# Sliding-window self-attention: two key tiles of a query merged by a predicated copy in PSUM

## The chip, the cores and the metric

The kernel runs on one core of a Trainium2 chip. A core has TensorE (matrix products and transposes, results into PSUM), VectorE, ScalarE, GpSimd (no access to PSUM) and queues that start DMAs. The engines run side by side and wait for one another through semaphores. The metric is the device time of one execution in microseconds. Three runs of the kernel before took 1294.59, 1294.94 and 1297.86 us; their median is 1294.94 us.

## What is computed

The program is one decoder layer on x of shape (4, 256, 256): self-attention, cross-attention, and a mixture of experts, each followed by the residual sum and a layer norm. The change touches self-attention alone, which is, cut down:

```python
q, k = rope(q), rope(k)                    # 32 query heads of 64, 8 key/value heads, T = 256
logits = einsum("bqhmd,bkhd->bhmqk", q, k) * SM_SCALE
mask = (j > i) | (j <= i - 128)            # causal, window of 128
logits = where(mask, -inf, logits)
m = max(logits); e = exp(logits - m)
w = e / (sum(e) + exp(sinks - m))          # one sink logit per head
out = einsum("bhmqk,bkhd->bqhmd", w, v) @ out_w.T + out_b
```

With tiles of 128 rows, queries of tile 0 see the keys j <= i of tile 0. A query i of tile 1 sees the keys j > i of tile 0 and the keys j <= i of tile 1: for each column j of the tile exactly one of the two.

## The kernel before

`self_attention` loops over the four batches. In a batch, 12 jobs (`JOBS`: six chunks of 512 columns by two query tiles) project x to keys, queries and values: TensorE multiplies (line 305), VectorE adds the bias (lines 400 and, for the values, 411), GpSimd and VectorE apply the rope (lines 454, 405, 353), TensorE transposes the keys and queries (line 243) and ScalarE copies them out of PSUM (lines 505, 507).

The heads are taken in 16 halves h of two heads each, and each half runs through these steps:

- `scores(h)` on TensorE: for both heads the mask enters the PSUM tile `score` as a product of the identity with the bf16 mask (line 254, 384 columns); the products of queries and keys (line 258) accumulate on it, 128 columns for query tile 0 and 256 for query tile 1. `score` has two slots, h % 2, of one bank per head, so `scores(h)` waits for the exponentials of h-2.
- `maxima(h)` on VectorE (line 359): two reductions, over 256 and over 512 values per partition, and for every second h the sink sum (line 363).
- `exponentials(h)` on ScalarE (line 520): two of 128 and two of 256 columns, each with its sum.
- `denominators` on VectorE (lines 370, 375), once for two halves, and on GpSimd two products that normalise (line 472).
- `turn_probs(h)` on TensorE (line 270): six transposes into the two banks of `turn`, after `copy_probs(h-1)` has freed them.
- `copy_probs(h)` on VectorE (line 382): one copy of 768 columns to `probsT`.
- `weigh_values(pair)` on TensorE for every four halves (line 281): the product with the values; ScalarE copies the result (line 533), and TensorE projects it (line 292) into `score`'s slot 0.

Every engine works through a list in an order written by hand. With a lag of four, step s handles the scores and maxima of half s and the turned probabilities of half s-4. Steps 0 to 4 run within jobs 7 to 11 (`FIRST` is 7), steps 5 to 19 after them. In step s TensorE takes scores(s), then at s = 8, 12 and 16 the product with the values, then turn_probs(s-4); VectorE takes maxima(s), denominators, copy_probs(s-4); ScalarE takes exponentials(s) and at s = 8, 12 and 16 the copies of the outputs. ScalarE's list begins, once, with the casts of identity and mask to bf16 (lines 494, 495), after a wait for the late DMAs. The next batch's third job starts once the layer norm's VectorE work lets its first bias sum run.

Of the kernel before, what the change touches and what calls it, by code (L numbers as in the profile page):

```python
# [65 lines left out]
def window_masks():  # L66

    i = np.arange(P)[:, None]
    j = np.arange(P)[None, :]
    diag = np.where(j > i, NEG, 0.0)  # L70
    behind = np.where(j <= i, NEG, 0.0)
    return np.concatenate([diag, behind, diag], 1).astype(np.float32)
# [7 lines left out]
def self_attention(nc, dram, keep):  # L80
# [12 lines left out]
    KEYS = P + 2 * P  # L93
    SPANS = ((0, P), (P, KEYS))
# [3 lines left out]
    with ExitStack() as ctx:  # L98
# [16 lines left out]
        masks = keep.x[:, 0:2, :].rearrange("p t d -> p (t d)")[:, 0:KEYS]  # L115
        masks_bf = sb("masks_bf", [P, KEYS], BF16)
        ident_bf = sb("ident_bf1", [P, P], BF16)
# [38 lines left out]
        consts_cast = sem("consts_cast")  # L156
# [12 lines left out]
        probs_copied = sem("probs_copied")  # L169
        score_done = sem("score_done")  # L170
# [22 lines left out]

        block = ctx.enter_context(nc.Block())

        @block.sync
        def _(sp):
# [10 lines left out]
            sp.dma_start(masks, dram["masks"]).then_inc(late_in, 16)  # L208
# [15 lines left out]
        def _(pe):  # L224
            for s in (proj_done, turn_done, probs_turned, score_done, pv_done, out_done):
                pe.sem_inc(s, 1)
            with pe.Fori(0, B) as b:
                def turn_qk(i):
# [3 lines left out]
                    for part in range(2 if c == Q_CHUNKS else 1):  # L232
                        f = fills_through(i) - 1 - (c == Q_CHUNKS) + part
                        if f < 2:
                            pe.wait_ge(probs_copied, at(b, N_HALVES, 0))
                        else:
                            pe.wait_ge(turn_copied, at(b, T_FILLS, f - 1))
# [8 lines left out]
                def scores(h):  # L246
# [27 lines left out]
                def weigh_values(pair):  # L274

                    pe.wait_ge(probs_copied, at(b, N_HALVES, 4 * (pair + 1)))
                    if pair:
                        pe.wait_ge(oT_copied, at(b, N_GROUPS, 2 * pair))
# [19 lines left out]
                for j, (q, c) in enumerate(JOBS):  # L298
# [12 lines left out]
                    if j == FIRST:  # L311
                        pe.wait_ge(consts_cast, 2)
# [21 lines left out]
        def _(dve):  # L334
            for s in (y_ready, cos_done, roped_ready, probs_copied, negm_ready, sink_arg_ready, den_ready,
                      rden_ready, z_ready, stats_ready, mv_ready, var_ready):
                dve.sem_inc(s, 1)
            dve.wait_ge(consts_in, 16 * N_CONSTS)
            with dve.Fori(0, B) as b:
# [14 lines left out]

                def maxima(h):
                    g, two = h // 2, slice(h % 2 * HEADS_H, (h % 2 + 1) * HEADS_H)
                    dve.wait_ge(score_done, at(b, N_HALVES, h + 1))
                    for q, (lo, hi) in enumerate(SPANS):
                        nc.vector.tensor_reduce(negm[:, g % 3, q, two], score[:, h % 2, :, lo:hi], AX_X, ALU.max, negate=True)\  # L359
                          .then_inc(negm_ready, 1)  # L360
                    if h % 2:
                        dve.wait_ge(negm_ready, at(b, 2 * N_HALVES, 2 * h + 2))
# [14 lines left out]
                def copy_probs(h):  # L377
                    g, lo = h // 2, h % 2 * HEADS_H * P
                    dve.wait_ge(probs_turned, at(b, N_HALVES, h + 1))
                    if h % 2 == 0 and g >= 3:  # L380
                        dve.wait_ge(pv_done, at(b, N_PAIR, (g - 3) // 2 + 1))
                    nc.vector.tensor_copy(  # L382
                        probsT[:, g % 3, :, lo:lo + HEADS_H * P].rearrange("p u (s t) -> p s u t", s=HEADS_H),
                        turn[:, :, 0:KEYS].rearrange("p s (u t) -> p s u t", u=3)).then_inc(probs_copied, 1)

                def half_step(step):

                    if step < N_HALVES:
                        maxima(step)
                    if step >= 2 and step % 2 == 0 and step // 2 <= N_GROUPS:  # L390
                        denominators(step // 2 - 1)
                    if step >= LAG:
# [1882 lines left out]
```

## Time and profile before

| What | Value |
|---|---|
| Median of three runs | 1294.94 us |
| Time of the profiled execution | 1297.55 us |
| Span of the profiled execution | 1295.7 us |
| TensorE busy | 1173.1 us, 91% of the span |
| VectorE busy | 921.4 us, 71% |
| ScalarE busy | 644.8 us, 50% |
| GpSimd busy | 444.1 us, 34% |
| Mean granted TensorE clock | 0.98 |
| Self-attention | about the first 385 us of the span |

The profile is of one execution. Busy shares are averages over the three stages, which have different limits. An instruction's row gives when it started, how long it took, and, in brackets, how long its engine had been idle before it and what ended that. On one engine an instruction starts a little before the one ahead of it has ended, so the time it takes in a sequence is the distance of starts. Times with a batch number are of the second batch (batch 1) unless said otherwise.

### The profile page before, as it was taken

How to read it: one execution, taken by the hardware profiler on the slowest of the kernel's cores; microseconds unless marked ns; L12 is line 12 of the kernel's file. 1: busy time of each engine (PE TensorE's matmuls, PEld its weight loads, DVE VectorE, ACT ScalarE, POOL GpSimd, SP SyncE). 2: the span in 40 equal slices, each digit the busy share in tenths (PEclk: the TensorE clock that was granted, in tenths of full speed). 3: DMA queues.
4: the chain of work that ended last, by engine and by line, in shares of the span. 5: the costliest groups of instructions: out<-in, count | busy, mean ns of one | idle time of the engine just before them, and what ended most of it. 6: DMA issues, size and time to landing. Idle time of an engine off the chain costs nothing.

```text
span 1295.7 us, 24647 instructions
## 1 busy us (share of the span) xinstructions
PE 1173.1 (91%) x7948; PEld 746.0 (58%) x7948; DVE 921.4 (71%) x1820; ACT 644.8 (50%) x1541; POOL 444.1 (34%) x586
## 2 busy tenths in 40 slices
PE   5989989999977889986998979989899999999997
PEld 2554555564556634564445644466344788888885
DVE  4856848839737878586785768677786777777776
ACT  1641632722724756683666836676576333333331
POOL 3745636627624600251003500044000243443343
PEclk9999999999997989998999989999899999999999
DMA  8000000000100010001000010000101333333311
GB/s 334 10 9 1 8 8 0 16 0 0 46 0 1 2 52 2 1 2 53 2 1 2 1 54 2 2 2 1 39 2 44 119 117 109 114 113 113 114 56 47
DMA packets 24372, 51.81 MB, mean 40 GB/s; under 512 B 4168, under 2 KB 8202, under 8 KB 24140
## 3 DMA queue, kind: packets, MB, share of 16 engines
q1 hardware_dynamic: 21788, 40.72, 9.8%
q10 hardware_dynamic: 2480, 9.77, 1.9%
q8 instruction: 57, 0.93, 0.3%
q14 instruction: 47, 0.39, 0.1%
HBM read 49.16 MB, written 1.32 MB: 39 GB/s over the span
## 4 chain that ended last, share of the span: by engine, by line
PE 51%; issue 8%; DVE 5%; ACT 3%; POOL 2%; DVEq 0%; ACTq 0%; POOLq 0%
PE outs L1497 8%; PE xscore L1477 8%; PE wide L755 7%; PE wide L1444 6%; PE wide L781 4%; PE outs L755 3%; PE xturn L755 3%; PE xscore L781 3%; PE wide L1344 3%; PE wide L1375 2%; ACT probs L2076 2%; PE xscore L1344 1%; DVE mx_part L1772 1%; DVE qTx L1797 1%; ACT kTx L2025 1%
## 5 line engine op out<-in xcount | busy, mean ns | idle before, releaser
L2076 ACT ACTIVATE probs<-xscore 128x512 f32<-128x512 f32 (+1 forms) x416 | 225.1, 593 | 118.9 <-PE xscore L1477 116.7
L1772 DVE TENSOR_REDUCE mx_part<-wide 128x1 f32<-128x448 f32 x352 | 197.9, 616 | 22.7 <-PE wide L1444 21.8
L1022 POOL TENSOR_TENSOR act_w<-prod,mix_w 128x512 f32<-128x512 f32 x66 | 107.0, 1622 | 183.5 <-DVE prod L926 177.9
L1477 PE MATMUL xscore<-qTx,kTx 128*128 128x256 bf16 (+1 forms) x832 | 137.6, 283 | 23.7 <-DVE qTx L1797 13.7
L1497 PE MATMUL outs<-probs,v 128*32 128x256 f32 (+2 forms) x1792 | 144.2, 396 | 0.1
L520 ACT ACTIVATE probs<-score,negm 128x128 f32<-128x128 f32 (+1 forms) x256 | 104.1, 418 | 59.2 <-DVE negm L359 59.2
L1477 PEld LDWEIGHTS xscore<-qTx,kTx 128*128 128x128 bf16 (+1 forms) x832 | 64.1, 100 | 120.3 <-ACT probs L2076 79.5
L472 POOL TENSOR_TENSOR probs<-probs,rden 128x256 f32<-128x256 f32 (+1 forms) x128 | 103.6, 839 | 58.7 <-DVE rden L375 58.7
L1444 PE MATMUL wide<-kTx,qT 128*128 128x448 bf16 (+1 forms) x448 | 108.4, 343 | 2.3 <-ACT v L2066 1.9
L305 PE MATMUL proj<-shared,xT 128*128 128x512 f32 x192 | 95.5, 626 | 11.0 <-DMA b_qkv<-in_qkv_b 9.3
L454 POOL TENSOR_TENSOR y_sin<-hT,sin 128x256 f32<-128x256 f32 x80 | 90.7, 1156 | 40.8 <-DVE hT L400 40.8
L755 PE MATMUL wide<-h_parts,w_parts 128*128 128x512 f32 x420 | 103.6, 394 | 0.5 <-DVE gated L918 0.5
L382 DVE COPY probsT<-turn 128x768 f32<-128x768 f32 x64 | 60.4, 944 | 60.2 <-PE turn L270 60.2
L755 PEld LDWEIGHTS wide<-h_parts,w_parts 128*128 128x128 f32 x420 | 78.4, 188 | 19.3 <-issue 1.3
L1344 PE MATMUL wide<-w_kv,ctxT 128*128 128x256 f32 (+1 forms) x272 | 73.6, 396 | 5.9 <-DVEq L1650 5.9
L1497 PEld LDWEIGHTS outs<-probs,v 128*32 128x32 f32 (+2 forms) x1792 | 35.4, 108 | 67.4 <-issue 34.7
L1375 PE MATMUL wide<-ident_bf,k_stack 128*128 128x128 bf16 (+1 forms) x832 | 56.1, 220 | 19.0 <-POOL k_stack L1956 12.4
L1922 POOL MEMSET q_stack<- 128x192 bf16 x4 | 1.0, 258 | 209.6 <-PE xturn L1461 209.6
L1079 ACT ACTIVATE th<-wide 128x512 f32<-128x512 f32 x35 | 20.9, 598 | 100.7 <-PE wide L755 100.7
L1772 DVE TENSOR_REDUCE mx<-wide 128x1 f32<-128x257 f32 x96 | 36.2, 419 | 48.2 <-PE wide L1444 40.3
L359 DVE TENSOR_REDUCE negm<-score 128x2 f32<-128x256 f32 (+1 forms) x128 | 64.9, 547 | 7.7 <-PE score L258 6.3
L918 DVE SCALAR_TENSOR_TENSOR gated<-th,wide 128x512 f32<-128x512 f32 x35 | 24.1, 688 | 61.3 <-ACT th L1079 61.3
(196 smaller groups left out, 2283.9 us busy)
## 6 DMA issues: line engine op xcount, KB each, us to landing
mix_w<-mix_rows SPq DMA_DIRECT2D x66, 256.0 KB, 3.3
weights<-in_pairs SPq DMA_DIRECT2D x33, 384.0 KB, 3.1
ctxT<-in_ctxT SPq DMA_DIRECT2D x3, 1601.0 KB, 6.9
shared<-in_qkv_wT ACTq DMA_DIRECT2D x3, 1024.0 KB, 10.0
w_out<-in_out_wT ACTq DMA_DIRECT2D x1, 2048.0 KB, 19.3
ctxT<-in_ctxT ACTq DMA_DIRECT2D x1, 1601.0 KB, 20.7
b_qkv<-in_qkv_b ACTq DMA_DIRECT2D x3, 512.0 KB, 11.0
xT<-in_xT SPq DMA_DIRECT2D x4, 256.0 KB, 2.7
```

Of the source, the lines that this page charges most:

```text
L305: mm = nc.tensor.matmul(proj[j % 2][:, :], xT[:, k, q * P:(q + 1) * P], w_qkv[:, k, c * CHUNK:(c + 1) * CHUNK], start=(k == 0), stop=(k == ...
L454: op = nc.gpsimd.tensor_tensor(y_sin[:, i % 3, :].rearrange("p (h d) -> p h d", d=DH)[:, :, lo:lo + DH // 2], y[:, i % 3, :].rearrange("p ...
L472: op = nc.gpsimd.tensor_tensor(p, p, rden[:, g % 3, q, two].unsqueeze(2).broadcast_to([P, HEADS_H, hi - lo]), ALU.mult)
L520: op = nc.scalar.activation(probs[:, h % PROB_SLOTS, side, lo:hi], score[:, h % 2, side, lo:hi], ACT.Exp, bias=negm[:, g % 3, q, m:m + 1], ...
L755: mm = nc.tensor.matmul(bank[:, :], self.w_parts[slot][:, w, lo:lo + P], self.h_parts[c][:, h, k, :], start=(k == 0 and i == 0), stop=(k = ...
L1022: self.nc.gpsimd.tensor_tensor(self.act_w[:, par, :], self.prod[:, par, :], self.mix[c][:, slot, :], ALU.mult)\
L1344: mm = nc.tensor.matmul(out[0:n, 0:D], keys, w, start=(i == 0), stop=(i == len(parts) - 1))
L1444: nc.tensor.matmul(max_bank(g, i)[:, 0:cols], qT0[:, h, q * P:(q + 1) * P], kT[:, h, lo:lo + cols], start=True, stop=True).then_inc(wide_d ...
L1477: mm = nc.tensor.matmul(score[pair][0:n, e * T:(e + 1) * T], kT[:, g * GH + j, t * P:t * P + n], qT[:, g % 2, j, :], start=True, stop=True)
L1497: mm = nc.tensor.matmul(outs[32 * j:32 * j + V_COLS, side_, :], v1[0:rows, v_tile, g * GH + j, :], probs[0:rows, (slot + j // 2) % 6, j % ...
L1772: nc.vector.tensor_reduce(mx_part[:, q, e, c - 1:c] if c else mx[:, q, e, 0:1], max_bank(g, i)[:, 0:cols], AX_X, ALU.max).then_inc(mx_read ...
L2076: nc.scalar.activation(probs[0:n, m % 6, :, :].rearrange("p e t -> p (e t)"), score[pair][0:n, :], ACT.Exp).then_inc(exp_done, 1)
```

## The change

The masks leave TensorE. `scores` writes four blocks of 128 columns per head: the products of query tile 0 to block 0, of query tile 1 with key tile 0 to block 1, and of query tile 1 with key tile 1 to block 3. Block 2 holds -1e30 from a memset before the loop. On VectorE a new step `merge(h)` copies blocks 2 and 3 over blocks 0 and 1 where the integer mask `replaced` says so, and what follows works on 256 columns per head: one reduction over 512 values, four exponentials of 128 columns, one normalising product, four transposes. The transposes go to `turn` by block, so bank 0 holds block 0 of both heads, which ScalarE copies (`copy_first`), and bank 1 the merged square, which VectorE spreads to the two key tiles with one product with the 0/1 mask `sides`. VectorE's order in a step becomes merge(s), copy_probs(s-4), maxima(s), denominators; ScalarE's becomes copies of outputs, copy_first(s-4), exponentials(s). `turn_probs` and `weigh_values` wait for `first_copied` beside `probs_copied`. The casts of identity and mask on ScalarE go, one DMA of masks becomes two, and the late DMAs are waited for by VectorE at job 7 and by GpSimd.

```diff
-    return np.concatenate([diag, behind, diag], 1).astype(np.float32)
+    return np.concatenate([j > i, j <= i], 1)
...
-    KEYS = P + 2 * P
-    SPANS = ((0, P), (P, KEYS))
+    KEYS = QT * P
...
+        def key_blocks(held, side, q):
+            blocks = score[:, held, side, :].rearrange("p (u k) -> p u k", k=P)
+            return blocks[:, 0:1, :] if q == 0 else blocks[:, 1:CHUNK // P:2, :]
...
-            sp.dma_start(masks, dram["masks"]).then_inc(late_in, 16)
+            sp.dma_start(replaced[:, :], dram["replaced"]).then_inc(late_in, 16)
+            sp.dma_start(sides[:, :, :], dram["sides"].rearrange("p (u t) -> p u t", u=2)).then_inc(late_in, 16)
...
-                    for side in range(HEADS_H):
-                        nc.tensor.matmul(score[:, held, side, 0:KEYS], ident_bf[:, :], masks_bf[:, :], start=True, stop=False)
-                    for q, (lo, hi) in enumerate(SPANS):
+                    for q in range(QT):
                         for side in range(HEADS_H):
                             r = slice(side * DH, (side + 1) * DH)
-                            mm = nc.tensor.matmul(score[:, held, side, lo:hi], qT[r, h, q * P:(q + 1) * P],
-                                                  kT[r, g, 0:hi - lo], start=False, stop=(q == 1))
+                            keys = kT[r, g, 0:(q + 1) * P].rearrange("p (u k) -> p u k", k=P)
+                            mm = nc.tensor.matmul(key_blocks(held, side, q), qT[r, h, q * P:(q + 1) * P], keys,
+                                                  start=True, stop=True)
...
                     pe.wait_ge(probs_copied, at(b, N_HALVES, h))
-                    for side in range(HEADS_H):
-                        for u in range(3):
-                            mm = nc.tensor.transpose(turn[:, side, u * P:(u + 1) * P],
+                    pe.wait_ge(first_copied, at(b, N_HALVES, h))
+                    for u in range(QT):
+                        for side in range(HEADS_H):
+                            mm = nc.tensor.transpose(turn[:, u, side * P:(side + 1) * P],
                                                      probs[:, h % PROB_SLOTS, side, u * P:(u + 1) * P], keep.ident[:, :])
...
+            nc.vector.memset(score[:, :, :, 2 * P:3 * P], NEG).then_inc(never_set, 1)
...
+                def merge(h):
+                    dve.wait_ge(score_done, at(b, N_HALVES, h + 1))
+                    dve.sem_inc(keep.passed, 1)
+                    nc.vector.copy_predicated(score[:, h % 2, :, 0:KEYS], replaced[:, :].unsqueeze(1).broadcast_to([P, HEADS_H, KEYS]),
+                                              score[:, h % 2, :, KEYS:2 * KEYS]).then_inc(merged, 1)
...
-                    dve.wait_ge(score_done, at(b, N_HALVES, h + 1))
-                    for q, (lo, hi) in enumerate(SPANS):
-                        nc.vector.tensor_reduce(negm[:, g % 3, q, two], score[:, h % 2, :, lo:hi], AX_X, ALU.max, negate=True)\
-                          .then_inc(negm_ready, 1)
+                    dve.wait_ge(merged, at(b, N_HALVES, h + 1))
+                    nc.vector.tensor_reduce(negm[:, g % 3, :, two].rearrange("p q s -> p s q"),
+                                            score[:, h % 2, :, 0:KEYS].rearrange("p s (q k) -> p s q k", k=P), AX_X, ALU.max,
+                                            negate=True).then_inc(negm_ready, 1)
...
-                    nc.vector.tensor_copy(
-                        probsT[:, g % 3, :, lo:lo + HEADS_H * P].rearrange("p u (s t) -> p s u t", s=HEADS_H),
-                        turn[:, :, 0:KEYS].rearrange("p s (u t) -> p s u t", u=3)).then_inc(probs_copied, 1)
+                    nc.vector.tensor_tensor(probsT[:, g % 3, 1:3, columns].rearrange("p u (s t) -> p u s t", s=HEADS_H),
+                                            turn[:, 1, 0:HEADS_H * P].rearrange("p (s t) -> p s t", s=HEADS_H).unsqueeze(1).broadcast_to([P, 2, HEADS_H, P]),
+                                            sides[:, :, :].unsqueeze(2).broadcast_to([P, 2, HEADS_H, P]), ALU.mult)\
+                      .then_inc(probs_copied, 1)
...
                     if step < N_HALVES:
+                        merge(step)
+                    if step >= LAG:
+                        copy_probs(step - LAG)
+                    if step < N_HALVES:
                         maxima(step)
                     if step >= 2 and step % 2 == 0 and step // 2 <= N_GROUPS:
                         denominators(step // 2 - 1)
-                    if step >= LAG:
-                        copy_probs(step - LAG)
...
-            act.wait_ge(consts_in, 16 * N_CONSTS)
-            act.wait_ge(late_in, 16 * 3)
-            nc.scalar.activation(ident_bf[:, :], keep.ident[:, :], ACT.Copy).then_inc(consts_cast, 1)
-            nc.scalar.activation(masks_bf[:, :], masks, ACT.Copy).then_inc(consts_cast, 1)
...
+                def copy_first(h):
+                    g, columns = h // 2, slice(h % 2 * HEADS_H * P, (h % 2 + 1) * HEADS_H * P)
+                    act.wait_ge(probs_turned, at(b, N_HALVES, h + 1))
...
+                    nc.scalar.activation(probsT[:, g % 3, 0, columns], turn[:, 0, 0:HEADS_H * P], ACT.Copy).then_inc(first_copied, 1)
...
-                for step in range(LAG + 1, STEPS):
-                    if step < N_HALVES:
-                        exponentials(step)
+                for step in range(LAG, STEPS):
                     h = step - LAG
                     if h >= 4 and h % 4 == 0:
                         copy_outputs(h // 4 - 1)
+                    copy_first(h)
+                    if LAG < step < N_HALVES:
+                        exponentials(step)
                 copy_outputs(N_PAIR - 1)
```

## Rows read from the trace of the kernel before

**Rows 1.** The page's part 1: busy us, share of the span and instructions by engine.

```profile
PE 1173.1 (91%) x7948; PEld 746.0 (58%) x7948; DVE 921.4 (71%) x1820; ACT 644.8 (50%) x1541; POOL 444.1 (34%) x586
```

**Rows 2.** Windows: stretch, length, busy us (PE PEld DVE ACT POOL), clock, DMA, GB/s.

```profile
142.00:176.00 34.00, 30.09 (x218) 17.53 (x218) 26.07 (x55) 24.45 (x112) 20.70 (x26) 1.00 0.05 15
```

**Rows 3.** Timeline, TensorE, batch 1: start, length (us), engine, line, operation, idle before.

```profile
138.16 0.49 PE L254 MATMUL score<-masks_bf,ident_bf 128*128 128x384 bf16 x2
...
141.69 0.49 PE L254 MATMUL score<-masks_bf,ident_bf 128*128 128x384 bf16 x2
...
142.11 0.93 PE L258 MATMUL score<-kT,qT 64*128 64x128 f32 x8
...
143.25 0.87 PE L270 MATMUL turn<-ident,probs 128*128 128x128 f32 x6 [0.22 <-ACT qT L507]
```

**Rows 4.** Timeline of batch 1, VectorE, in the job of 131.47 us.

```profile
131.47 0.68 DVE L400 TENSOR_TENSOR hT<-proj,b_qkv 128x512 f32<-128x512 f32 x1
...
132.67 1.22 DVE L405 TENSOR_TENSOR y_cos<-hT,cos 128x512 f32<-128x512 f32 x1
...
133.81 1.01 DVE L359 TENSOR_REDUCE negm<-score 128x2 f32<-128x256 f32 x2
...
134.85 0.17 DVE L363 TENSOR_TENSOR sink_arg<-negm,sinks 128x8 f32<-128x8 f32 x1
```

**Rows 5.** Timeline of batch 1, TensorE: three of the four products with the values.

```profile
152.00 2.79 PE L281 MATMUL proj<-probsT,v 128*64 128x512 f32 x12 [0.21 <-DVE probsT L382]
...
164.10 2.79 PE L281 MATMUL proj<-probsT,v 128*64 128x512 f32 x12 [0.90 <-DVE probsT L382]
...
175.54 2.80 PE L281 MATMUL proj<-probsT,v 128*64 128x512 f32 x12 [1.44 <-DVE probsT L382]
```

**Rows 6.** Timeline of batch 1, VectorE: copies of the turned probabilities.

```profile
155.64 0.96 DVE L382 COPY probsT<-turn 128x768 f32<-128x768 f32 x1 [2.46 <-PE turn L270]
...
174.47 0.94 DVE L382 COPY probsT<-turn 128x768 f32<-128x768 f32 x1
```

**Rows 7.** Groups by line and shape, count, busy us, mean ns; last: min/median/max.

```profile
L359 DVE TENSOR_REDUCE negm<-score 128x2 f32<-128x512 f32 x64 | 43.3, 677 | 0.0
...
L520 ACT ACTIVATE probs<-score,negm 128x128 f32<-128x128 f32 x128 | 45.8, 362 | 59.2 <-DVE negm L359 59.2
...
L411 DVE TENSOR_TENSOR v<-proj,b_qkv 128x512 f32<-128x512 f32 x8 | 5.4, 681 | 0.1
...
L2066 ACT ACTIVATE v<-wide x24: 365/392/411, 432.5 to 896.0; 128x256 f32<-128x256 f32 x24
```

**Rows 8.** Timeline of the start, batch 0, all engines.

```profile
18.82 1.09 PE L243 MATMUL turn<-ident,k_twice 128*128 128x128 f32 x8 [1.75 <-DVE k_twice L353]
...
19.75 1.88 PE L305 MATMUL proj<-shared,xT 128*128 128x512 f32 x4
...
20.94 1.28 ACT L494 ACT_TABLE_LOAD   x1 [20.94 <-DMA b_out<-in_out_b]
...
22.87 1.07 ACT L505 ACTIVATE kT<-turn 128x512 f32<-128x512 f32 x2
...
23.59 1.22 PE L243 MATMUL turn<-ident,k_twice 128*128 128x128 f32 x8 [1.96 <-ACT kT L505]
...
24.59 3.47 PE L305 MATMUL proj<-shared,xT 128*128 128x512 f32 x4
...
28.10 0.69 DVE L400 TENSOR_TENSOR hT<-proj,b_qkv 128x512 f32<-128x512 f32 x1 [2.95 <-PE proj L305]
```

**Rows 9.** Windows of batches 0 and 1, columns as in rows 2.

```profile
21.00:24.50 3.50, 1.54 (x10) 0.93 (x9) 3.48 (x5) 3.17 (x6) 3.33 (x3) 0.98 0.97 365
...
24.50:28.00 3.50, 3.50 (x7) 1.44 (x6) 0.65 (x1) 0.94 (x2) 1.23 (x2) 0.53 1.07 403
...
112.00:116.00 4.00, 2.13 (x12) 1.31 (x11) 3.43 (x4) 0.87 (x2) 2.90 (x3) 1.00 0.00 0
```

**Rows 10.** Timeline of batch 1, TensorE: the last turned probabilities.

```profile
188.59 0.85 PE L270 MATMUL turn<-ident,probs 128*128 128x128 f32 x6 [1.23 <-DVE probsT L382]
```

More of the change, by code:

```diff
@@ L92, in self_attention @@
     PROB_SLOTS = 6
-    KEYS = P + 2 * P
-    SPANS = ((0, P), (P, KEYS))
+    KEYS = QT * P
+    assert QT == 2 and WINDOW == P
     STEPS = N_HALVES + LAG
@@ L114, in self_attention @@
         sin = sb("sin", [P, QT, DH])
-        masks = keep.x[:, 0:2, :].rearrange("p t d -> p (t d)")[:, 0:KEYS]
-        masks_bf = sb("masks_bf", [P, KEYS], BF16)
-        ident_bf = sb("ident_bf1", [P, P], BF16)
+        replaced = sb("replaced", [P, KEYS], I32)
+        sides = sb("sides", [P, 2, P])
         half_power = sb("half_power1", [P, 1])
@@ L169, in self_attention @@
         probs_copied = sem("probs_copied")
+        first_copied = sem("first_copied")
         score_done = sem("score_done")
@@ L469, in _ @@
                     pool.wait_ge(rden_ready, at(b, N_GROUPS, g + 1))
-                    for q, (lo, hi) in enumerate(SPANS):
-                        p = probs[:, h % PROB_SLOTS, :, lo:hi]
-                        op = nc.gpsimd.tensor_tensor(
-                            p, p, rden[:, g % 3, q, two].unsqueeze(2).broadcast_to([P, HEADS_H, hi - lo]), ALU.mult)
-                    op.then_inc(normed, 1)
+                    p = probs[:, h % PROB_SLOTS, :, :].rearrange("p s (q k) -> p s q k", k=P)
+                    nc.gpsimd.tensor_tensor(
+                        p, p, rden[:, g % 3, :, two].rearrange("p q s -> p s q").unsqueeze(3).broadcast_to([P, HEADS_H, QT, P]),
+                        ALU.mult).then_inc(normed, 1)
                     if h == N_HALVES // 2:
@@ L482, in _ @@
         def _(act):
-            for s in (turn_copied, exp_done, sink_exp_done, oT_copied):
+            for s in (turn_copied, exp_done, sink_exp_done, oT_copied, first_copied):
                 act.sem_inc(s, 1)
@@ L515, in exponentials @@
                         act.wait_ge(den_ready, at(b, N_GROUPS, g - 2))
-                    act.wait_ge(negm_ready, at(b, 2 * N_HALVES, 2 * h + 2))
-                    for q, (lo, hi) in enumerate(SPANS):
+                    act.wait_ge(negm_ready, at(b, N_HALVES, h + 1))
+                    for q in range(QT):
                         for side in range(HEADS_H):
                             m = h % 2 * HEADS_H + side
-                            op = nc.scalar.activation(probs[:, h % PROB_SLOTS, side, lo:hi], score[:, h % 2, side, lo:hi],
+                            keys = slice(q * P, (q + 1) * P)
+                            op = nc.scalar.activation(probs[:, h % PROB_SLOTS, side, keys], score[:, h % 2, side, keys],
                                                       ACT.Exp, bias=negm[:, g % 3, q, m:m + 1],
@@ L526, in exponentials @@
                         nc.scalar.activation(sink_exp[:, g % 3], sink_arg[:, g % 3], ACT.Exp).then_inc(sink_exp_done, 1)
+                def copy_first(h):
+                    g, columns = h // 2, slice(h % 2 * HEADS_H * P, (h % 2 + 1) * HEADS_H * P)
+                    act.wait_ge(probs_turned, at(b, N_HALVES, h + 1))
+                    if h % 2 == 0 and g >= 3:
+                        act.wait_ge(pv_done, at(b, N_PAIR, (g - 3) // 2 + 1))
+                    nc.scalar.activation(probsT[:, g % 3, 0, columns], turn[:, 0, 0:HEADS_H * P], ACT.Copy).then_inc(first_copied, 1)
                 def copy_outputs(pair):
@@ L2160, in host_layout @@
     cos, sin = rope_tables()
+    masks = window_masks()
     tiles = -(-L_ALL // P)
```

20 lines of the change are left out of this document (10 added, 10 removed).

## The prediction

> **What bounds the kernel now.** I read the page first: TensorE is busy for 91% of the span, VectorE for 71% [rows 1]. That invites the conclusion that work taken off TensorE shortens the kernel. The page covers three stages, though, and the change touches only self-attention, the first 385 us, so I went on to the windows of one batch, then to the timelines of each engine, where what counts is which wait ends last. In the half steps after the projections (142 to 176 us) TensorE has 30.1 of 34 us of matmuls and VectorE 26.1 [rows 2]: neither is full, because the work goes round a ring. A half step is scores (TensorE), maxima (VectorE), exponentials (ScalarE), and scores(h) may not start before exponentials(h-2) have left their score buffer. VectorE serves this ring and the copies of the turned probabilities. Where TensorE is held for long, in the product with the values, VectorE waits 2.46 us for the transposes behind it, but only with its copy; the maxima of that half step stand ahead of the copy in its queue, so the exponentials run meanwhile [rows 6].
>
> While projections run (jobs 7 to 11), a job takes 3.53 us (the distance of two mask products, 138.16 and 141.69) and TensorE fills it [rows 3]. VectorE fills it too: bias and rope sum 1.20, the cosine product 1.14, two maxima 1.04 and the sink sum 0.17, in all 3.55 [rows 4]. Two engines are level here, so relief for one of them alone gives nothing.
>
> **The change, part by part.** For each half step, 64 in all:
>
> TensorE loses the mask products, 0.41 from their start to the first score product (0.42 by 141.69 and 142.11), and two of six transposes: six take 0.87 [rows 3] and eight of the same size 1.09 [rows 8], 0.11 each, so four take 0.65. That is 0.63 x 64 = 40 us of TensorE time, all of the change's possible gain in the loop. It counts only where TensorE is last.
>
> ScalarE's two exponentials of 256 become 128 wide: four of 0.36 [rows 7], about 1.5 in all with the reading of the last sum. It gains a copy of 128x256 out of PSUM, 0.38 by the 0.365 to 0.411 of a copy of that size [rows 7]. GpSimd gets one product in place of two; it is off the path, so I take nothing.
>
> VectorE loses one maximum and a copy of 768 and gains a merge and a product of 512. The product has one operand in PSUM and one in SBUF, as the bias sum of the values at line 411 has: 0.68 [rows 7]. One maximum over 512 takes 0.68 [rows 7]. A next instruction begins some 0.08 before the one ahead ends, so each of these costs 0.60 in a row. The merge has no row. It reads 512 values from PSUM and a mask from SBUF and writes PSUM. I take 0.68 too, as its two-operand neighbour. Bounds: 0.41, the maximum over 256 (1.04 less the 0.6 step of the second) from below, and 1.22, the cosine product while GpSimd runs [rows 4], from above. Nothing excludes either end. So VectorE has 3 x 0.60 where it had 0.93 and 0.87: no relief.
>
> By the Trainium skill, SBUF — State Buffer, section "Who interferes with whom", a VectorE instruction with at most one SBUF input does not contend with GpSimd, and one with two does. The merge has one, so by that rule it stays near 0.68 and the sum is the one below; by the contended row it is the first rival's. The trace agrees for line 411 against line 405 [rows 4, 7].
>
> What matters more is order. The new queue is merge(h), product(h-4), maximum(h). Queued behind the product's wait for transposes(h-4) are now the maximum, the exponentials and through them scores(h+2). The path becomes longer by the merge and the product, which takes the cover away that the old order gave.
>
> *Jobs 7 to 11.* TensorE's saving leaves VectorE alone as the limit. A job costs 1.20 + 1.14 + merge 0.60 + 0.12 until its result is signalled (the sink sum begins 1.04, not 0.93, after two maxima [rows 4]) + maximum 0.60 = 3.66, with the sink sum (0.12 + 0.17 more) 3.95. From 131.47, with 0.27 more for the job ahead: the next starts at 131.74, then 135.69, and 3.97 later (with the two small instructions for the denominators, an estimate of 0.31 by the sink sum's 0.17) 139.66. There is no cosine product in that job: maximum(3) ends 2.61 later at 142.27. Wakening 0.04 (134.85 follows 134.82) [rows 4], exponentials 1.5, the copy of the last turned queries 0.60 (two of that size take 1.07 [rows 8]) and 0.13 for TensorE to wake (175.54 after 174.47 + 0.94) [rows 5, 6] bring the first transposes to 144.6 against 143.25 [rows 3]: **+1.3**.
>
> *First transposes to first product with values.* Before: 152.00 - 143.25 = 8.75 [rows 3, 5]. After: maximum(4) stands behind product(0), and ScalarE's copy(0), which frees the transposes(1), behind exponentials(4): 0.69 + 0.60 + 0.68 + 0.04 + 1.45 + 0.38 + 0.13 = 3.97. Then transposes(1) with their wake 0.69, product 0.60, maximum 0.68, the next half step on VectorE (sink sum 0.04 + 0.17, merge and product 1.20, maximum 0.68) 2.09, exponentials 0.04 + 1.50, wake 0.13, scores(8) 0.87 (0.93 less the overlap with what follows) = 6.60. Together 10.57: **+1.8**.
>
> *From one product with values to the next.* Before 12.10 and 11.44 [rows 5]. After: that product 2.73, transposes 0.69, product of probabilities 0.60, maximum 0.68, exponentials 0.04 + 1.50, wake 0.13, scores 0.93 + 0.04, merge 0.60, product 0.60, maximum 0.68, exponentials 0.04 + 1.50, wake 0.13, scores 0.87 = 11.76. The second time the end is copy(11), 0.38, behind exponentials(14), in place of a score: 11.2. Sum 23.0 against 23.5: **-0.5**.
>
> *End of the batch.* TensorE works through the output products without VectorE on the path. Four sets of transposes give 0.22 each, and the wait of the last set for the copy (1.23 idle [rows 10]) shrinks by 0.95 - 0.68: **-1.2**.
>
> A batch: 1.3 + 1.8 - 0.5 - 1.2 = +1.4, four of them **+5.6**.
>
> *Start, once.* ScalarE casts the masks before its first copy, and for that waits for DMAs until 20.94, then loads its table [rows 8]. Without the casts the table follows the first turned keys (19.47, the first four of the eight transposes from 18.82): the first copy at about 20.8, not 22.87. TensorE's turn at 23.59, idle 1.96 for that copy, then moves to 21.65, the next projection to 22.65, ending at 24.5 at full clock. VectorE, which sat idle 2.95 before 28.10, goes on at 25.07 [rows 8]: **-3.0**, with 1.9 if that projection still takes 3.47, as it did at half clock [rows 8, 9]. The added load of SP's queue delays what follows in it by one issue; the masks are now needed only at job 7, some 10 us after they land. The memset falls into VectorE's idle start. Nothing is taken for either.
>
> Sum: +5.6 - 3.0 = **+2.6 us**. The profiled execution took 1297.55 us (its span is 1295.7) and the median of the runs is 1294.94, so 1300.2 on the profile's own scale and **1297.5** as a median. About 0.3%, 3.9 us, is what a measurement of this kernel can tell from no change: faster means below 1291.1, slower above 1298.8.
>
> **The rivals.**
>
> *A dear merge (the slower side).* Seven merges a batch lie in the sums above (jobs 7 to 10, and half steps 6, 10, 14): 28 in all, 2.8 us for each 0.1. From 0.73 on the kernel is slower by over 0.3%; at 1.22 it is 28 x 0.54 = 15 us more, 1312.6. For it: it is the only instruction that reads and writes PSUM at once. Against it: every 512-wide row with one PSUM operand has 0.68.
>
> *A cheap merge.* At 0.41 it gives 28 x 0.27 = 7.6 back: 1289.9. A purely masked write might be that; no two-operand row of 512 is.
>
> *TensorE is the bound after all.* Then the 40 us and the start come off whole: 1252. For it: 91% busy. Against it: VectorE's chain has no cover left, and its own three instructions fill what TensorE gives back.
>
> *The clock.* The change leaves TensorE idle more often. In 21 to 24.5 us matmuls ran for 1.54 of 3.5 us, and the 3.5 us after were granted 0.53, half of full speed [rows 9]; with 2.13 of 4 us (112 to 116) it stayed at 1.00 [rows 9]. By the sums above transposes and scores would run for 6.3 of the 10.6 us before the first product with values. A stretch at half clock that costs each batch as much as one projection lost there, 3.47 - 1.88 = 1.6 [rows 8], gives +6.4: 1304. The Trainium skill, TensorE: Matmul & The Clock Gate, section "Part 1: The HAM clock gate (the "warmup" mystery)", says that the throttled clock is the default and that activity releases it; by that rule the change could undo itself.
>
> That the change does not act as described (the untouched block overwritten, or masks loaded too late) would show in results or as a wait at job 7, not as a time I can put a number on.
>
> **How the numbers follow.** My forecast, 0.52: within 1293 to 1302 (the start by 1.1 less, a merge dearer by 0.05 = 1.4, or the 2.0 between the products with values not coming; as much below, if the first transposes come earlier). A dear merge 0.18, a cheap one 0.16, the clock 0.08, TensorE as the bound 0.06. Faster by over 0.3%: the cheap merge, mostly, TensorE, and hardly any of the forecast: 0.22. Slower: the dear merge, the clock and the upper end of the forecast, 0.11 of it: 0.37. The rest, 0.41, is within. The range 1288 to 1311 takes in the cheap merge and most of the dear one.
>
> **What would show it.** The merge's row: 0.68. Job spacing 3.7 to 3.9 with VectorE full and TensorE waiting for it. Maximum(h) late after transposes at each product with the values, at a spacing of about 11.7. ScalarE's first copy near 20.8. Granted clock 1.00 from 35 us on. I am wrong if jobs stay at 3.53 or less, if half steps fall under 2 us, or if the merge is far from 0.68.

## The result and the profile after

The changed kernel took 1317.69 us (median; 1314.39 to 1318.56), 1.0158 times the kernel before, with a 95% interval of 1.0136 to 1.0181. The forecast was 1297.5, the range ended at 1311: too low. The profiled execution has a span of 1315.0 us against 1295.7.

The busy times, part 1 of the page of the changed kernel, answer to [rows 1]:

```profile
PE 1166.8 (89%) x7692; PEld 733.0 (56%) x7692; DVE 924.1 (70%) x1821; ACT 654.3 (50%) x1606; POOL 409.7 (31%) x522
```

TensorE lost 256 instructions and should have lost some 40 us of work, yet it is busy for only 6.3 us less. The windows of batch 1 say why; columns as in [rows 2]:

```profile
142.00:176.00 34.00, 24.59 (x148) 13.51 (x148) 23.51 (x48) 21.25 (x101) 11.83 (x11) 0.85 0.06 15
144.00:146.00 2.00, 0.06 (x3) 0.01 (x1) 1.25 (x3) 1.94 (x10) 0.00 (x0) 1.00 0.01 4
146.00:148.00 2.00, 1.50 (x12) 0.93 (x12) 1.32 (x3) 0.00 (x0) 0.00 (x0) 1.00 0.00 0
148.00:150.00 2.00, 0.07 (x1) 0.10 (x2) 0.94 (x3) 1.78 (x9) 1.64 (x2) 0.50 0.00 0
150.00:152.00 2.00, 2.00 (x12) 1.54 (x12) 0.95 (x2) 0.38 (x1) 0.41 (x1) 0.50 0.00 0
...
178.00:180.00 2.00, 1.59 (x9) 0.94 (x10) 1.48 (x5) 1.51 (x10) 0.43 (x1) 0.68 0.00 0
180.00:182.00 2.00, 1.14 (x6) 0.75 (x7) 1.77 (x3) 1.10 (x6) 1.62 (x2) 0.50 0.00 0
```

The granted clock, 1.00 over all of this stretch before [rows 2], falls to 0.50 (1.2 GHz) twice in each batch; in batch 1 from about 148 to 158 us and from 178 to 186. TensorE's timeline of batch 1 shows what came ahead of it:

```profile
107.35 1.88 PE L312 MATMUL proj<-shared,xT 128*128 128x512 f32 x4
...
145.99 0.65 PE L276 MATMUL turn<-ident,probs 128*128 128x128 f32 x4 [1.94 <-ACT qT L520]
146.58 0.93 PE L263 MATMUL score<-kT,qT 64*128 64x128 f32 x8
149.93 1.09 PE L276 MATMUL turn<-ident,probs 128*128 128x128 f32 x4 [2.43 <-ACT probsT L548]
150.94 1.65 PE L263 MATMUL score<-kT,qT 64*128 64x128 f32 x8
...
158.15 2.82 PE L288 MATMUL proj<-probsT,v 128*64 128x512 f32 x12
...
169.90 2.79 PE L288 MATMUL proj<-probsT,v 128*64 128x512 f32 x12
...
176.20 0.93 PE L263 MATMUL score<-kT,qT 64*128 64x128 f32 x8 [1.32 <-ACT probs L534]
...
178.41 1.40 PE L263 MATMUL score<-kT,qT 64*128 64x128 f32 x8 [0.69 <-ACT probs L534]
...
181.71 4.68 PE L288 MATMUL proj<-probsT,v 128*64 128x512 f32 x12 [0.86 <-DVE probsT L397]
...
205.98 2.31 PE L312 MATMUL proj<-shared,xT 128*128 128x512 f32 x5
```

TensorE waited 1.94 us, worked 1.5, waited 2.43, and what followed ran at half clock: transposes 1.09 for 0.65, scores 1.65 for 0.93. The second stretch began behind shorter waits, of 1.32 and 0.69 us; in it the third product with the values took 4.68 for 2.79. Before, the wait ahead of the first transposes was 0.22 [rows 3]. The batch is 98.63 us long from first projection to first projection; before it was 92.72 (106.39 to 199.11 on its timeline).

The groups by line and shape (count, busy us, mean ns) show that the instructions themselves cost what was expected; answers to [rows 7]:

```profile
L367 DVE COPY_PREDICATED score<-replaced,score 128x512 f32<-128x512 int32 x64 | 44.3, 692 | 7.5 <-PE score L263 7.2
L397 DVE TENSOR_TENSOR probsT<-turn,sides 128x512 f32<-128x512 f32 x64 | 44.1, 688 | 83.0 <-PE turn L276 83.0
L373 DVE TENSOR_REDUCE negm<-score 128x4 f32<-128x512 f32 x64 | 43.8, 684 | 0.6
```

VectorE's timeline in the last jobs of batch 1, answer to [rows 4], and ScalarE's at the start, answer to [rows 8]:

```profile
132.78 0.68 DVE L418 TENSOR_TENSOR hT<-proj,b_qkv 128x512 f32<-128x512 f32 x1
...
136.74 0.69 DVE L418 TENSOR_TENSOR hT<-proj,b_qkv 128x512 f32<-128x512 f32 x1
...
140.73 0.68 DVE L429 TENSOR_TENSOR v<-proj,b_qkv 128x512 f32<-128x512 f32 x1
141.32 1.16 DVE L361 TENSOR_TENSOR roped<-y_cos,y_sin 128x512 f32<-128x512 f32 x1
```

```profile
13.88 1.28 ACT L518 ACT_TABLE_LOAD   x1 [13.88 <-issue]
18.25 1.09 ACT L518 ACTIVATE kT<-turn 128x512 f32<-128x512 f32 x2 [3.09 <-PE turn L249]
```

The jobs are 3.96 and 3.99 apart, VectorE full. The last rope sum took 1.16, not the usual 0.68. It began 0.43 us into a normalising product of GpSimd, which has 512 columns (140.89, 1.05 us long). Before, the same sum took 0.74 (139.20): it began 0.42 us into the first of GpSimd's two products, which had 256 columns (138.78, 0.61 us long). In both kernels it ended some 0.55 us after that product, in every batch. ScalarE's first copy is at 18.25 (before 22.87).

### The profile page after: what moved, and what is told of

It is laid out like the page before. It is cut to its first block, busy times and chain, and to the rows that moved or that the text cites. A ratio compares the mean times of both kernels' runs of the same rounds, so it can differ in the third digit from the quotient of the medians.

```text
span 1315.0 us, 24171 instructions
## 1 busy us (share of the span) xinstructions
PE 1166.8 (89%) x7692; PEld 733.0 (56%) x7692; DVE 924.1 (70%) x1821; ACT 654.3 (50%) x1606; POOL 409.7 (31%) x522
## 3 DMA queue, kind: packets, MB, share of 16 engines
HBM read 49.22 MB, written 1.32 MB: 38 GB/s over the span
## 4 chain that ended last, share of the span: by engine, by line
PE 50%; issue 8%; DVE 5%; ACT 3%; POOL 2%; DVEq 0%; POOLq 0%; ACTq 0%
PE outs L1520 8%; PE xscore L1500 7%; PE wide L778 7%; PE wide L1467 6%; PE wide L804 3%; PE outs L778 3%; PE xturn L778 3%; PE xscore L804 3%; PE wide L1367 3%; PE wide L1398 2%; ACT probs L2099 2%; PE xscore L1367 1%; DVE mx_part L1795 1%; DVE qTx L1820 1%; ACT kTx L2048 1%
## 5 line engine op out<-in xcount | busy, mean ns | idle before, releaser
L534 ACT ACTIVATE probs<-score,negm 128x128 f32<-128x128 f32 x256 | 90.4, 365 | 70.0 <-DVE negm L373 70.0
L489 POOL TENSOR_TENSOR probs<-probs,rden 128x512 f32<-128x512 f32 x64 | 67.6, 1075 | 129.2 <-DVE rden L390 129.2
L397 DVE TENSOR_TENSOR probsT<-turn,sides 128x512 f32<-128x512 f32 x64 | 44.1, 688 | 83.0 <-PE turn L276 83.0
L263 PE MATMUL score<-kT,qT 64*128 64x128 f32 (+1 forms) x512 | 70.9, 403 | 21.5 <-ACT probs L534 21.5
L276 PE MATMUL turn<-ident,probs 128*128 128x128 f32 x256 | 48.9, 322 | 20.3 <-ACT probsT L548 8.5
```

Source lines behind the costliest of these rows:

```text
L534: op = nc.scalar.activation(probs[:, h % PROB_SLOTS, side, keys], score[:, h % 2, side, keys], ACT.Exp, bias=negm[:, g % 3, q, m:m + 1], a ...
```

## The experiments

**The changed kernel with TensorE's gaps filled.** 23 products per batch whose result nothing uses are put where TensorE waits (`proj[0]` is free there).

```diff
+    FILL = {('turn', 4): 4, ('turn', 5): 5, ('scores', 6): 1, ('scores', 7): 3, ('scores', 8): 2, ...}
...
+                    for _ in range(count):
+                        nc.tensor.matmul(proj[0][:, 0:D], keep.ident[:, :], w_out[:, 0, 0, :], start=True, stop=True)
```

> The changed kernel with extra products of TensorE (23 a batch, 128x256, into the free bank of proj, their result used by nothing) in the gaps where it waits: before transposes(0) and (1) and before scores(6, 7, 8, 10, 11, 12, 14, 15). Theory A, the two half-clock stretches a batch (148 to 158 us and 178 to 186 us in batch 1 of the changed kernel) come from those gaps and cost about 4.5 us a batch: the clock stays at 1.00 after 35 us, first transposes to first product with the values falls from 12.16 to about 10.6, the third product from 4.68 to 2.8, and the time is 1297 to 1304. Theory B, the new ring is simply longer and the clock is a consequence without a price: the time stays at 1315 to 1320 or rises with the added work.

1306.48 us, 1.0074 (1.0045 to 1.0104): more work on TensorE and 11 us less time, though not down to the 1304 that theory A allowed. Both half-clock stretches are gone, but a new one appears at the head of each later batch, behind a wait for the rope of the keys; from its timeline:

```profile
112.21 1.25 PE L250 MATMUL turn<-ident,k_twice 128*128 128x128 f32 x8 [1.97 <-DVE k_twice L379]
113.25 3.43 PE L328 MATMUL proj<-shared,xT 128*128 128x512 f32 x4
```

So four more products per batch went ahead of these transposes.

```diff
+                    if j == 2:
+                        pe.wait_ge(probs_copied, at(b, N_HALVES, 0))
+                        pe.wait_ge(first_copied, at(b, N_HALVES, 0))
+                        for _ in range(4):
+                            nc.tensor.matmul(turn[:, 0, 0:T], keep.ident[:, :], xT[:, 0, :], start=True, stop=True)
```

> The first filled kernel with four more such products a batch ahead of the transposes of the keys (into the bank of turn that these then write), where the first one still had a half-clock projection of 3.43 at the head of each batch. Theory A (clock): no stretch after 35 us is below 1.00, the batch is 94.1, as my sum had it (92.7 + 1.4), and the time is 1296 to 1301. Theory B (the ring is longer than my sum): the clock is whole, but the batch stays at 95.6 or more, and the time at 1303 or above.

1302.79 us, 1.0045 (1.0029 to 1.0062); span 1301.5. In self-attention no stretch from 35 to 390 us is below 1.00. The time and the batch (94.86 us) lie between the two theories: the clock is whole, and the ring is somewhat longer than my sum. Windows and timeline of batch 1:

```profile
144.00:146.00 2.00, 1.98 (x15) 1.31 (x15) 1.14 (x2) 0.11 (x1) 0.00 (x0) 1.00 0.00 0
146.00:148.00 2.00, 2.00 (x10) 1.45 (x8) 1.12 (x4) 1.78 (x9) 1.46 (x2) 1.00 0.00 0
```

```profile
105.47 3.60 PE L328 MATMUL proj<-shared,xT 128*128 128x512 f32 x8
...
144.16 0.66 PE L292 MATMUL turn<-ident,probs 128*128 128x128 f32 x4
...
155.01 2.79 PE L304 MATMUL proj<-probsT,v 128*64 128x512 f32 x12
...
166.75 2.80 PE L304 MATMUL proj<-probsT,v 128*64 128x512 f32 x12
...
177.95 2.79 PE L304 MATMUL proj<-probsT,v 128*64 128x512 f32 x12 [1.18 <-DVE probsT L420]
...
200.33 3.60 PE L328 MATMUL proj<-shared,xT 128*128 128x512 f32 x8
```

The same order, the same instructions on VectorE and ScalarE, and 13.5 us less span (14.9 by the medians): that is the clock's share, or a little less than it, since the filling costs something too. What is left, 5.8 us of span over the kernel before, is the rest of the change.

**The mask products out of the kernel before, nothing else**; the probabilities are then not masked.

```diff
-                    for side in range(HEADS_H):
-                        nc.tensor.matmul(score[:, held, side, 0:KEYS], ident_bf[:, :], masks_bf[:, :], start=True, stop=False)
...
```

> The kernel before without the mask products (line 254), so its probabilities are not masked; everything else stays. If TensorE is the bound in the half steps, 64 x 0.41 = 26 us go: about 1269. If VectorE and the ring bind, little goes: 1288 to 1296, with the job at 3.4 to 3.5 and clock at 1.00 after 35 us.

1293.84 us, 0.9987 (0.997 to 1.0004). The 128 products were 26 us of TensorE time (64 times 0.41), and by the interval at most 4 us came off the whole. TensorE is not the bound in this loop, though it is busy for 91% of the span.

**Only VectorE's order put back in the changed kernel** (merge, maximum, denominators, then the product).

```diff
-                    if step >= LAG:
-                        copy_probs(step - LAG)
                     if step < N_HALVES:
                         maxima(step)
...
+                    if step >= LAG:
+                        copy_probs(step - LAG)
```

> The changed kernel with VectorE's old order alone: merge, maximum, denominators, then the product. ScalarE keeps the copy of the first block ahead of the exponentials; there is no filling. If the order of VectorE costs what the chains say (first transposes to first product with the values about 2 us shorter, since maximum and exponentials no longer stand behind the transposes), the batch is 2.5 us shorter apart from the clock: 1303 to 1312. If the order is harmless here: 1315 to 1320. If ScalarE's copy behind the exponentials was not what made the other reordered kernel slow: 1335 or more.

1304.73 us, 1.0062 (1.0045 to 1.0079): 13 us less than the changed kernel. From the first transposes to the first product with the values it takes 9.31 (143.23 to 152.54), not 12.16. The clock still falls twice in each batch, for a shorter time; in batch 1 it is at half from about 145 to 148 us, behind one wait of 1.94 and a next one of only 0.43.

**ScalarE's order put back too** (exponentials ahead of the copies, everywhere):

```diff
+                    if LAG < step < N_HALVES:
+                        exponentials(step)
                     h = step - LAG
...
                     copy_first(h)
-                    if LAG < step < N_HALVES:
-                        exponentials(step)
```

> The changed kernel with the old order: on VectorE merge, maximum, denominators, then the product of the probabilities; on ScalarE exponentials before the copies. Theory A1, the order (the maximum behind the product's wait) is what lengthens the ring and empties TensorE: the exponentials no longer wait for the transposes, first transposes to first product with the values is under 9.5, product to product is about 11.2, and the time is 1290 to 1300, or up to 1308 if the clock still falls. Theory A2, the merge in the ring is what costs, whatever the order: the time stays above 1310.

1342.33 us, 1.0367 (1.0338 to 1.0395): it adds 37.6 us to the kernel with VectorE's order alone. My expectation that the old order as a whole would repay was wrong: only VectorE's half of it does. From ScalarE's and TensorE's timelines:

```profile
152.65 0.36 ACT L533 ACTIVATE probs<-score,negm 128x128 f32<-128x128 f32 x1
153.00 0.37 ACT L533 ACTIVATE probs<-score,negm 128x128 f32<-128x128 f32 x1
153.34 0.39 ACT L547 ACTIVATE probsT<-turn 128x256 f32<-128x256 f32 x1
```

```profile
158.28 1.08 PE L276 MATMUL turn<-ident,probs 128*128 128x128 f32 x4 [1.01 <-ACT probsT L547]
...
164.59 4.49 PE L288 MATMUL proj<-probsT,v 128*64 128x512 f32 x12 [1.90 <-ACT probsT L547]
```

The new copy of block 0 lies behind four exponentials, and TensorE waits for it with the transposes and the product. Part of the 37.6 is again the clock, which falls four times in batch 1; this run does not part the two. A piece of work moved to another engine takes on that engine's queue.

**The new VectorE order in the kernel before** (copy ahead of maxima).

```diff
                     if step < N_HALVES:
+                        if step >= LAG:
+                            copy_probs(step - LAG)
                         maxima(step)
```

> The kernel before with one thing of the change: VectorE takes the copy of the probabilities ahead of the maxima. If the order has a price of its own: product to product with the values goes from 12.1 and 11.4 to about 13.8, the batch is 5 to 6 us longer and the time is 1315 to 1322. If the order is free: 1293 to 1298.

1328.43 us, 1.0253 (1.0219 to 1.0287), more than expected. The products with the values stand 15.0 and 13.2 us apart against 12.10 and 11.44 [rows 5]:

```profile
162.34 2.80 PE L281 MATMUL proj<-probsT,v 128*64 128x512 f32 x12
...
170.96 1.26 PE L270 MATMUL turn<-ident,probs 128*128 128x128 f32 x6
172.25 0.82 PE L254 MATMUL score<-masks_bf,ident_bf 128*128 128x384 bf16 x2
173.00 1.65 PE L258 MATMUL score<-kT,qT 64*128 64x128 f32 x8
...
177.32 2.79 PE L281 MATMUL proj<-probsT,v 128*64 128x512 f32 x12
```

Part of it is the clock: scores run at 1.65 for 0.93 here too. But by the windows the half-clock stretches from 35 to 400 us, one or two in a batch, make up some 17 us in all. At 1.65 for 0.93 that costs some 8 us (an estimate), of an excess of 34. Most of the excess is then the order.

**VectorE's old order, exponentials ahead of the copies only in half steps 8 and 12**, where the product with the values holds the transposes up; without and with filling products (19 per batch, not the 16 of the expectation).

```diff
...
                     if h >= 4 and h % 4 == 0:
+                        if step < N_HALVES:
+                            exponentials(step)
                         copy_outputs(h // 4 - 1)
                     copy_first(h)
-                    if LAG < step < N_HALVES:
+                    if LAG < step < N_HALVES and step % 4:
                         exponentials(step)
```

> The same orders without the filling products. The difference to the filled one is the clock alone: with two half-clock stretches a batch of some 2 us each, 1300 to 1308; if the shorter ring leaves TensorE busy enough by itself, 1285 to 1292 as the filled one.

1300.57 us, 1.0031 (1.0014 to 1.0047), with single times from 1297.17 to 1307.25; the profile is of the longest.

> VectorE's old order, ScalarE's exponentials ahead of its copies only in the half steps with a product of the values (8 and 12), and 16 filling products a batch in TensorE's gaps. By the chains the batch is about 1.1 us shorter than that of the kernel before, and the start 3 to 4 us: 1285 to 1291, faster than both kernels. If the merge, 0.69 per half step, cannot be hidden by any order: 1297 or more.

1289.22 us, 0.9945 (0.9924 to 0.9967): shorter than both kernels. The two differ only in the filling, 11.4 us; the longest time with it, 1292.12, is below the shortest without. From the timelines, the third product without filling, then the first products of batches 1 and 2 with it:

```profile
176.77 5.07 PE L288 MATMUL proj<-probsT,v 128*64 128x512 f32 x12 [1.12 <-DVE probsT L397]
```

```profile
148.54 2.79 PE L304 MATMUL proj<-probsT,v 128*64 128x512 f32 x12
...
240.32 2.79 PE L304 MATMUL proj<-probsT,v 128*64 128x512 f32 x12
```

A batch takes 91.78 us, against 92.70 by the same rows of the kernel before (152.00 and 244.70). With the new orders and the filled gaps and head it took 94.82 by the same rows (155.01 and 249.83). Over these rows the clock is at 1.00 in all three, so the two orders, each with its own filling, differ by 3.0 us a batch without the clock's part.

**The start alone**: the kernel before with the casts moved behind ScalarE's third copy job of each batch, and the masks in a tile of their own.

```diff
-            nc.scalar.activation(ident_bf[:, :], keep.ident[:, :], ACT.Copy).then_inc(consts_cast, 1)
-            nc.scalar.activation(masks_bf[:, :], masks, ACT.Copy).then_inc(consts_cast, 1)
...
+                    if i == 2:
+                        act.wait_ge(late_in, 16 * 3)
+                        nc.scalar.activation(ident_bf[:, :], keep.ident[:, :], ACT.Copy).then_inc(consts_cast, 1)
+                        nc.scalar.activation(masks_bf[:, :], masks, ACT.Copy).then_inc(consts_cast, 1)
...
```

> The kernel before with one thing changed: ScalarE's casts of identity and mask, and the wait for the late DMAs that they carry, stand behind its third copy of turned keys and queries in each batch and no longer ahead of its list; the masks have a tile of their own. Nothing is left out. Theory (the start's term of the prediction, -3.0): the two clock-independent gains of the start come without the merge, since ScalarE's first copy no longer waits for the late DMAs: first copy near 18.3 us (22.87 before, 18.25 in the changed kernel), no projection at half clock at 24.6 us, the bias sum of job 7 some 3 to 4 us earlier than the 35.38 of before; the whole 3 to 4 us shorter, 1291 to 1292.5, as the casts cost the other three batches at most a few tenths each on an engine that is off the path there. Rival (the earlier start is lost again before the first batch ends, since batch 0 still waits for weights and constants): first copy early, whole unchanged within 1294 to 1297, and the start's term stays a number that paid for nothing.

1293.62 us, 0.9984 (0.9972 to 0.9995). ScalarE's and TensorE's timelines:

```profile
13.90 1.28 ACT L501 ACT_TABLE_LOAD   x1 [13.90 <-issue]
19.08 1.08 ACT L501 ACTIVATE kT<-turn 128x512 f32<-128x512 f32 x2 [3.90 <-PE turn L243]
```

```profile
148.68 2.79 PE L281 MATMUL proj<-probsT,v 128*64 128x512 f32 x12 [0.21 <-DVE probsT L382]
```

The product of batch 1 comes 3.3 us earlier than in [rows 5], and the half-clock projection of [rows 8] is gone. Of the 3.3, 0.4 is there already at the first bias sum, which waits for the DMA of the identity (13.80, before 14.24); the other 2.9 is the edit's. The ratio shows 2.1 us on the whole (0.6 to 3.6 by the interval): less than the 3 to 4 expected, but 2.9 fits. By the last product with the values (373.12 against 376.45) the earlier start is kept to the end of the stage.

**The merge paid twice** in the kernel with the filled gaps and head.

```diff
+                    nc.vector.copy_predicated(second[:, :, :], replaced[:, :].unsqueeze(1).broadcast_to([P, HEADS_H, KEYS]),
+                                              score[:, h % 2, :, KEYS:2 * KEYS]).then_inc(merged, 1)
...
```

> The changed kernel with the filling products of e5_filled_head, and the merge paid twice: ahead of each predicated copy stands a second one of the same source and mask whose target is a tile in SBUF that nothing reads. It measures what the merge's price is worth on the path, with the clock kept at full speed. The extra copy should take about 0.69 (the merge's own row) and cost 0.61 in a sequence. Theory (the prediction's count: of 16 merges in a batch seven lie on the path, 28 in all): 1302.8 + 28 x 0.61 = 1320, within 1316 to 1324, and of the four pieces of a batch the first two grow, by some 2.4 to the first transposes (four jobs) and by 0.6 to 1.2 from there to the first product with the values, the stretches between products by 0.6 each, the end of the batch by less than 0.3. Rival A (every merge lies on the path, a fully serial VectorE): 1302.8 + 64 x 0.61 = 1342. Rival B (the merge is hidden and only the order of VectorE's queue costs): 1303 to 1306.

1327.38 us, 1.0248 (1.0227 to 1.027), above the expected range. VectorE's and TensorE's timelines of batch 1:

```profile
149.35 0.73 DVE L391 COPY_PREDICATED second<-replaced,score 128x512 f32<-128x512 int32 x1
149.98 0.69 DVE L393 COPY_PREDICATED score<-replaced,score 128x512 f32<-128x512 int32 x1
```

```profile
164.69 2.79 PE L305 MATMUL proj<-probsT,v 128*64 128x512 f32 x12
...
177.42 2.79 PE L305 MATMUL proj<-probsT,v 128*64 128x512 f32 x12
...
190.00 2.79 PE L305 MATMUL proj<-probsT,v 128*64 128x512 f32 x12 [1.93 <-DVE probsT L423]
```

Batch 1 takes 100.07 us, 5.21 more than without the second copy (94.86); at 0.63 a piece that is 8.3 merges on the path, where I had counted seven. To the first transposes it is +2.57 and at the end of the batch 0.0, as expected. From the first transposes to the first product it is +0.26, under the 0.6 expected, and between products +2.37 (25.31 against 22.94), about twice the 1.2 expected. That is 21 us for four batches; the rest of the 24.6 falls together with two new half-clock stretches (86 to 94 and 290 to 296 us), which this run does not price.

## Why the prediction was wrong

Batch 1 by the prediction's own pieces, in us more than before:

| Piece | Predicted | Changed kernel | Same, gaps and head filled |
|---|---|---|---|
| Jobs to the first transposes | +1.3 | +1.78 | +1.83 |
| First transposes to first product with the values | +1.8 | +3.41 | +2.10 |
| From that to the third product | -0.5 | 0.0 | -0.60 |
| End of the batch | -1.2 | +0.70 | -1.19 |
| Batch | +1.4 | +5.9 | +2.1 |

**The step that failed is "The clock".** I made it a rival with a chance of 0.08 and priced it at one half-clock stretch per batch, 1.6 us, instead of working it into the sum. The stretches came in every batch and there were two of them. In batch 1 they cost 3.8 us (the sum of the differences between the last two columns, 5.9 - 2.1), and over the whole 13.5 us of span. By itself the rival reached only 1304, and the range ended at 1311. I had the two things in hand that should have made it a term. My own sums said that TensorE would do 6.3 of 10.6 us of work before the first product with the values, and [rows 9] showed one stretch of idleness that cost the clock. I weighed against it the stretch of 112 to 116 us, which stayed at 1.00 with 2.13 of 4 us busy. But a mean over 4 us does not show how the waits lie. In the changed kernel the clock fell behind waits of 1.94 and 2.43 us with 1.5 us of work between them, and again behind 1.32 and 0.69. "Granted clock 1.00 from 35 us on" was wrong for the same reason.

The Trainium skill, TensorE: Matmul & The Clock Gate, section "A second HAM failure mode: psum-queue depth-cycling", tells of a kernel in which short idles between groups of matmuls made the clock swing and cost throughput. The traces agree: with the gaps and the head filled the clock stays at 1.00 in self-attention, and the span is 13.5 us shorter.

**What held with the clock at full speed** is in the last column. The distances between products come out as 11.74 and 11.20, predicted 11.76 and 11.2; the end of the batch is -1.19. The prices hold: merge 0.692 (taken 0.68), product 0.688, maximum 0.684. So neither the dear merge (from 0.73 on) nor the cheap one happened. TensorE as the bound fell with the run without mask products.

**One more term was mis-sized.** "GpSimd gets one product in place of two; it is off the path, so I take nothing": the one product is wider than the first of the two was, and the rope's sum of the last job, which begins some 0.43 us into it, takes 1.16 us for 0.68 (0.74 before). That is the 0.5 of the first piece. The Trainium skill, SBUF — State Buffer, section "Who interferes with whom", says that a VectorE instruction with two SBUF inputs contends with a GpSimd instruction that reads SBUF; this row agrees, and I had applied the rule to the merge alone.

The second piece is 0.3 longer in the filled kernel than summed, and that is the filling's own. The last two filling products run from 153.19 for 1.03 us, and scores(8) begins behind them at 154.15. By the sum's steps it would have begun at 153.86 (an estimate: the exponentials begin at 152.23, with 1.50 for them and 0.13 to wake).

**The start** gained what was predicted, but by another road. I had put the table load behind the first turned keys and the first copy at 20.8. The load ran at 13.88, ahead of the copy's wait, and the copy at 18.25 (19.29 in the filled kernel). In the filled kernel the bias sum of job 7 comes at 32.32 for 35.38, 3.1 earlier, where 3.0 was predicted; the bias sums ahead of it follow one another every 2.46 us, and what went is VectorE's idle time of 2.95 [rows 8]. That a sum over a copy placed too late gave the same number is luck. In the changed kernel itself the bias sum comes at 31.23, 4.15 earlier, but 1.18 of that is there at the first bias sum of the execution (13.06, before 14.24), which waits for the DMA of the identity.

So the filled kernel adds up: -3.1 at the start and four batches at +2.14 give +5.5 (the last product with the values comes at 381.96 for 376.45), and the span says +5.8. The forecast's +2.6 becomes +5.6 with four times 0.48 for the rope's sum and four times 0.28 for the filling. With the clock at full speed the kernel ran at 1302.8: slower, just beyond the forecast's own 1302 and inside the range.

**The order** was seen rightly ("what matters more is order"), and the runs price it: VectorE's order alone is worth 13 us of the changed kernel, part of it through the clock. With the clock at 1.00 the new orders cost 3.0 us a batch against VectorE's old order with the exponentials ahead in half steps 8 and 12. In the latter orders, with the gaps filled, the kernel with the merge is faster than the one before, 91.78 us a batch against 92.70.

## What to carry to other kernels

When an edit takes work off a busy engine that is not the bound, look at where its idle time will lie: here new waits of TensorE, of 0.69 to 2.43 us, cost 13.5 us by the clock, and a few products that nobody reads bought it back. When a step changes engines, place it in the new engine's queue by who waits for it, half step by half step, and look again at every instruction that will run beside one that grew. The predicated copy took what its two-operand neighbour took (0.692 and 0.688); what decided was its place in the queue.

## What was not expected of the hardware

- Adding 27 products per batch to TensorE made the kernel 14.9 us shorter, and filling the first gaps moved a half-clock stretch to a place (112 to 118 us) that had been at 1.00 in the changed kernel, though TensorE's wait for the rope of the keys was the same in both (1.97 and, in the changed kernel, 1.96 us). One wait alone did not decide it.
- ScalarE's table load runs ahead of the wait of the first copy in the changed kernel (13.88, the copy at 18.25) and with the casts moved (13.90, 19.08), but behind the wait for the late DMAs in the kernel before (20.94 [rows 8]). Each takes 1.28 us in all three.
- The same rope sum of 512 columns takes 0.68 alone, 0.74 when it begins some 0.4 us into a GpSimd product of 256 columns (0.61 long), and 1.16 when it begins as far into one of 512 (1.05 long): it grows by as much as the product does. The product of 512 columns that GpSimd begins during the sum takes 1.5 in both kernels, for 1.05.
